# Two graph layers in one block, with half-precision splits and attention rows written four node blocks at a time

## The edit

Layers 2 and 3 now run in one block of 26 quads. The scale of layer 3's halves and that of the weighted rows come from bounds (largest weight times row norms; a norm of W1 and the bias) worked out once, in layer 2's second quad. The halves of layer 3 are made from each finished quad of layer 2, over `acc`, and stored to the gather table quad by quad. In layer 3 the exponentials, the weighted rows and their halves are made quad by quad, one quad behind the node steps, and stored; the exponent is taken against the largest `a_src` of the first quad, no more than 1 above and 9 below it, or the general way is taken. The seventh piece buffer, xd, y and the sums move into memory that was free or shared. The attention stage starts with its steps and masks. Core of the diff:

```diff
-SPREAD = 10.0
+UP = 1.0
+DOWN = 9.0
+STEEP = 2.0 ** 60
...
+        halves = {1: wh_line[:, 0:NB * 2 * D].rearrange("p (b k f) -> p b k f", k=2, f=D),
+                  2: acc[:].bitcast(F16).rearrange("p (b k f) -> p b k f", k=2, f=D)}
+        scale_of = {1: unit, 2: unit2}
...
+                            def exponentials(q):
+
+                                a, z, _, _ = of_quad(q)
+                                act.wait_ge(operand_ready, q + 2)
+                                if q:
+                                    act.wait_ge(low_ready, 2 * q)
+                                nc.scalar.activation(e_q[:, 0, a:z], e_arg[:, a:z], ACT.Exp)
+                                nc.scalar.activation(e_q[:, 1, a:z], e_arg[:, a:z], ACT.Exp, scale=0.2).then_inc(e_ready, 1)
+
+                            def high(q, kind):
+                                _, _, _, w = of_quad(q)
+                                blocks = quad_blocks(q)
+                                act.wait_ge(hw_ready, 2 * q + kind + 1)
+                                nc.scalar.copy(half(blocks.start, blocks.stop, kind, 0),
+                                               (lead, hb)[kind][:, w].rearrange("p (k f) -> p k f", f=D)).then_inc(high_ready, 1)
...
                                     act.wait_ge(tr_ps, Q + 1)
-                                    nc.scalar.copy(acc[:, at], bank[4][:, w]).then_inc(nodes_ready, 1)
+                                    if q == 0:
+                                        act.wait_ge(scaled, 8)
+                                    nc.scalar.activation(halves[2][:, blocks, 0, :], bank[4][:, w].rearrange("p (k f) -> p k f", f=D),
+                                                         ACT.Copy, scale=unit2[:, 2:3]).then_inc(hi_ready, 1)
                                     return
+                                if q:
+                                    high(q - 1, 0)
+                                    high(q - 1, 1)
                                 act.wait_ge(stat, NL * q + 3)
                                 nc.scalar.activation(rstd[:, a:z], mv[:, a:z, 1], ACT.Sqrt, bias=eps[:, 0:1], scale=1.0).then_inc(sq, 1)
                                 act.wait_ge(x1T_ps, q + 1)
...
+                            for Q in range(NQ2):
+                                take(Q)
+                            exponentials(NQA - 1)
+                            high(NQA - 1, 0)
+                            high(NQA - 1, 1)
+                            act.wait_ge(last_stored, 32 * NQA)
                     with act.Else():
...
+                            def keep_halves(q):
+
+                                blocks = quad_blocks(q)
+                                sp.wait_ge(nodes_ready, q + 1)
+                                sp.dma_start(ztab[2][blocks.start * P:blocks.stop * P, :].rearrange("(k p) f -> p k f", p=P),
+                                             halves[2][:, blocks, :, :].rearrange("p k h f -> p k (h f)")).then_inc(ztab_out, 16)
+
+                            def keep_weighted(q):
+
+                                blocks = quad_blocks(q)
+                                sp.wait_ge(low_ready, 2 * q + 2)
+                                sp.dma_start(wtab[blocks.start * P:blocks.stop * P, :].rearrange("(k p) f -> p k f", p=P),
+                                             wh_bits[:, blocks, :]).then_inc(table_out, 16)
...
+                            def scale_from(tile, bound, n):
+
+                                nc.vector.tensor_scalar(tile[:, 0:1], bound, 2.0 ** -100, None, ALU.max).then_inc(scaled, 1)
+                                dve.wait_ge(scaled, n + 1)
+                                bits = tile[:].bitcast(I32)
+                                nc.vector.tensor_scalar(bits[:, 1:2], bits[:, 0:1], EXPONENT, None, ALU.bitwise_and).then_inc(scaled, 1)
+                                dve.wait_ge(scaled, n + 2)
+                                nc.vector.tensor_scalar(bits[:, 2:3], bits[:, 1:2], -1.0, float(267 << 23), ALU.mult, ALU.add).then_inc(scaled, 1)
+                                nc.vector.tensor_scalar(bits[:, 3:4], bits[:, 1:2], float(13 << 23), None, ALU.subtract).then_inc(scaled, 1)
...
+                            def bounds():
+
+                                nc.vector.tensor_reduce(bnd[:, 0:1], w0[:, 1, :, :], AX.XY, ALU.max, apply_absolute_value=True)
+                                nc.vector.memset(bnd[:, 1:2], 0.0).then_inc(link, 1)
+                                nc.vector.tensor_reduce(bnd[0:EA1, 2:3], w0e[:, 1, :], AX.X, ALU.max, apply_absolute_value=True)
+                                dve.wait_ge(link, 1)
+                                nc.vector.tensor_reduce(bnd[0:EA1, 1:2], eaT, AX.X, ALU.max, apply_absolute_value=True)
+                                nc.vector.tensor_tensor(hb[:, 0:D], w1[:], w1[:], ALU.mult).then_inc(link, 1)
+                                dve.wait_ge(link, 2)
+                                nc.vector.tensor_scalar(bnd[:, 0:1], bnd[:, 0:1], unit[:, 0:1], 2.0 * LE, ALU.mult, ALU.mult)
+                                nc.vector.tensor_tensor(bnd[0:EA1, 1:2], bnd[0:EA1, 1:2], bnd[0:EA1, 2:3], ALU.mult).then_inc(small_ready, 1)
+                                dve.wait_ge(small_ps, 1)
+                                nc.vector.tensor_reduce(bnd[:, 2:3], bank[6][:, P:2 * P], AX.X, ALU.max).then_inc(operand_ready, 1)
+                                scale_from(unit2, bank[6][:, 0:1], 4)
+                                nc.vector.tensor_reduce(bnd[:, 0:1], bias_row[:], AX.X, ALU.max, apply_absolute_value=True).then_inc(link, 1)
+                                dve.wait_ge(link, 3)
+                                dve.wait_ge(scalar_made, 2)
+                                nc.vector.tensor_tensor(bnd[:, 0:1], bnd[:, 0:1], bnd[:, 3:4], ALU.add).then_inc(link, 1)
+                                dve.wait_ge(link, 4)
+                                scale_from(unit_w, bnd[:, 0:1], 8)
...
-                                if not last:
+                                if k == 1:
                                     mx.then_inc(y_ready, 1)
                                     dve.wait_ge(y_ready, Q + 1)
                                     nc.vector.tensor_copy(feat[:, at], y[:, w])
-                                    nc.vector.tensor_reduce(largest[:, q:q + 1], y[:, w], AX.X, ALU.max, apply_absolute_value=True)
+                                    dve.wait_ge(hi_ready, PC + q + 1)
+                                    nc.vector.scalar_tensor_tensor(out=halves[2][:, blocks, 1, :],
+                                                                   in0=bank[4][:, w].rearrange("p (k f) -> p k f", f=D),
+                                                                   scalar=unit2[:, 2:3], in1=halves[2][:, blocks, 0, :],
+                                                                   op0=ALU.mult, op1=ALU.subtract).then_inc(nodes_ready, 1)
...
+                                                        ).then_inc(operand_ready, 1)
+
+                            def weigh(q):
+
+                                a, z, _, w = of_quad(q)
+                                blocks = quad_blocks(q)
+                                dve.wait_ge(e_ready, q + 1)
+                                nc.vector.tensor_scalar(es_q[:, :, a:z], e_q[:, :, a:z], unit_w[:, 2:3], None, ALU.mult).then_inc(link, 1)
+                                nc.vector.tensor_scalar(ew_q[:, :, a:z], e_q[:, :, a:z], 2.0 ** 14, None, ALU.mult).then_inc(link, 1)
...
+                                                        es_q[:, 0, a:z].unsqueeze(2).to_broadcast([P, z - a, D]), ALU.mult).then_inc(hw_ready, 1)
+                                nc.vector.tensor_tensor(rows, rows, es_q[:, 1, a:z].unsqueeze(2).to_broadcast([P, z - a, D]), ALU.mult
+                                                        ).then_inc(hw_ready, 1)
+                                highs = wh[:, blocks, D:D + 2 * HE + 1:2 * HE].rearrange("p b k -> p k b")
+                                nc.vector.tensor_copy(highs, ew_q[:, :, a:z]).then_inc(link, 1)
+                                dve.wait_ge(link, 5 + 3 * q + 3)
+                                nc.vector.tensor_tensor(wh[:, blocks, HE + D:HE + D + 2 * HE + 1:2 * HE].rearrange("p b k -> p k b"),
+                                                        ew_q[:, :, a:z], highs, ALU.subtract)
+                                for kind in range(2):
+                                    dve.wait_ge(high_ready, 2 * q + kind + 1)
+                                    nc.vector.tensor_tensor(half(blocks.start, blocks.stop, kind, 1),
+                                                            (lead, hb)[kind][:, w].rearrange("p (k f) -> p k f", f=D),
+                                                            half(blocks.start, blocks.stop, kind, 0), ALU.subtract).then_inc(low_ready, 1)
+
...
+                            for Q in range(NQ2 + 1):
```

(130 more changed lines are left out.)

395 lines of the change are left out of this document (169 added, 226 removed).

## What the kernel has to compute

```python
for l in range(3):                                  # 6250 nodes, 128 features, 106250 edges
    m = concatenate([x[src], x[dst], edge_attr]) @ Wm[l].T + bm[l]
    x = leaky_relu(segment_sum(m, dst), 0.01)
x = layernorm(x_in + leaky_relu(x, 0.01))
h = x @ W;  a_src = h @ att_src;  a_dst = h @ att_dst
e = leaky_relu(a_src[src] + a_dst[dst], 0.2)
alpha = exp(e - segment_max(e, dst));  alpha = alpha / segment_sum(alpha, dst)[dst]
out = layernorm(x + segment_sum(alpha * h[src], dst) + bias)
```

## Where the time went without the edit

| | before |
|---|---|
| median of 3 runs | 1740.11 us |
| the profiled execution's own time | 1736.53 us |
| its span in the profile | 1734.8 us |
| TensorE matmul busy | 1490.4 us (86%) |
| VectorE busy | 1159.5 us (67%) |
| ScalarE busy | 818.1 us (47%) |
| GpSimd busy | 1080.4 us (62%) |
| granted TensorE clock, mean | 0.935 |
| DMA moved | 386.66 MB, 223 GB/s |

### Its profile

One profiled execution on the slowest core, in us unless ns is written; L12 is line 12 of the kernel. 1 busy time (PEld: TensorE's weight loads), 2 busy tenths in 40 slices (PEclk: granted clock), 3 DMA queues, 4 the chain that ended last, 5 costly groups with the idle time before them and its releaser, 6 DMA issues. The chain is left out here.

```text
span 1734.8 us, 30377 instructions
## 1 busy us (share of the span) xinstructions
PE 1490.4 (86%) x11511; PEld 1111.2 (64%) x11511; DVE 1159.5 (67%) x2373; ACT 818.1 (47%) x1692; POOL 1080.4 (62%) x970
## 2 busy tenths in 40 slices
PE   5487888988897899999789999996299999999995
PEld 4266677777675555555445555654178888888884
DVE  7788999999996111111123344343889999999996
ACT  3356666666665100000121111111489888888885
POOL 6378888788881477777637777773047666645650
PEclk9789999999998999999889999997599999999998
DMA  5356667676775978888299889872877676766661
GB/s 156 110 188 221 224 243 252 236 254 210 259 246 190 356 237 273 258 259 252 70 344 292 264 265 285 264 214 71 254 233 230 214 213 216 221 199 198 209 195 41
DMA packets 209115, 386.66 MB, mean 223 GB/s; under 512 B 21913, under 2 KB 179559, under 8 KB 203840
## 3 DMA queue, kind: packets, MB, share of 16 engines
q1 hardware_dynamic: 136676, 258.16, 45.4%
q0 software_dynamic: 39584, 107.06, 20.2%
q10 hardware_dynamic: 32700, 19.37, 3.6%
HBM read 299.21 MB, written 85.29 MB: 222 GB/s over the span
## 5 line engine op out<-in xcount | busy, mean ns | idle before, releaser
L1000 POOL DMA_INDIRECT shared<-rows_hi_lo,edge_pairs x432 | 429.6, 995 | 228.3 <-issue 122.3
L1351 PE MATMUL wide<-l_piece,l_x_hi_lo 128*128 128x384 f16 (+1 forms) x2548 | 436.1, 326 | 15.3 <-DMA l_piece<-counts 9.2
L2019 PE MATMUL bank<-att_wh,shared 128*128 128x258 f16 x2352 | 395.2, 274 | 0.0
L2019 PE MATMUL wide<-att_wh,shared 128*128 128x258 f16 x1274 | 335.7, 275 | 39.8 <-DVE shared L1890 35.2
L1351 PEld LDWEIGHTS wide<-l_piece,l_x_hi_lo 128*128 128x128 f16 x2548 | 243.4, 100 | 180.6 <-issue 49.3
L1811 POOL DMA_INDIRECT acc<-weighted_rows,edge_pairs x188 | 220.0, 1170 | 217.3 <-DMA weighted_rows<-att_wh 89.7
L2076 ACT ACTIVATE att_steps<-feat,att_steep_src 128x384 bf16<-128x384 f32 (+1 forms) x637 | 325.8, 589 | 35.0 <-DVE shared L1890 34.5
L896 ACT CAST count_stage<-wide 128x784 f16<-128x784 f32 x296 | 238.7, 813 | 153.5 <-PE wide L821 148.4
L2019 PEld LDWEIGHTS bank<-att_wh,shared 128*128 128x128 f16 x2352 | 230.2, 98 | 30.8
L860 PE MATMUL bank<-zs,count_stage 128*128 128x256 f16 x1813 | 247.1, 279 | 0.3 <-PE bank L838 0.3
L821 PE MATMUL wide<-shared 128*128 128x196 f16 x1184 | 162.0, 264 | 70.2 <-DVE shared L730 67.2
(11 more groups left out here) (267 smaller groups left out, 1831.8 us busy)
## 6 DMA issues: line engine op xcount, KB each, us to landing
l_piece<-counts SPq DMA_DIRECT2D x168, 672.0 KB, 5.0
counts<-count_stage SPq DMA_DIRECT2D x37, 1568.0 KB
shared<-counts SPq DMA_DIRECT2D x84, 672.0 KB, 4.6
shared<-rows_hi_lo,edge_pairs POOLq DMA_INDIRECT x552
weighted_rows<-att_wh SPq DMA_DIRECT2D x7, 906.5 KB, 10.2
rows_hi_lo<-l_x_hi_lo SPq DMA_DIRECT2D x14, 448.0 KB, 6.4
rows_hi_lo<-zs SPq DMA_DIRECT2D x7, 448.0 KB, 2.8
l_piece<-counts SPq DMA_DIRECT2D x14, 224.0 KB, 2.7
```

What stands on the lines that cost most here:

```text
L1000: pool.indirect_dma_start(rows16[:, t, :], None, ztab[l], bass.IndirectOffsetOnAxis(ap=gpairs[:, j, t, 0:1].bitcast(U32), axis=0)).then_in ...
L1351: mm = nc.tensor.matmul(bank[v][:, d0 * P:z * P], x2[:, b, half, :], piece[:, c, 0:z - d0, h * P:(h + 1) * P], start=(b == 0 and half == 0 ...
L2019: mm = nc.tensor.matmul(bank[2 * (d + 1) + kind][:, 0:2 * HE], masks[:, s % NV, kind, d, h, :], wh[:, b, kind * 2 * HE:(kind + 1) * 2 * HE ...
```

## Timing with the edit

New time over old: 0.9874, so faster.

The changed kernel takes 1717.7 us, the median of 4 runs (1712.24 to 1720.04), against 1739.7 us before (4 runs, 1738.91 to 1742.61): a ratio of 0.9874 with a 95% interval of 0.985 to 0.9898. Its profiled execution took 1712.24 us, the fastest of the four, with a span of 1710.5 us and a mean granted clock of 0.945 (before: 1734.8 us and 0.935), so the 24.3 us between the spans are a little more than the 22.0 us between the medians.

The account below looks back on a forecast made before the run. TensorE was taken to set the pace in layers 2 and 3 and in attention, with its waits between stages to be cut. 12 + 16 - 2 - 5 = 21 us won, so 1719 us, range 1706 to 1732.

Parts of the forecast that it names:

- First step: End of layer 2 into layer 3: of about 16.8 us in which TensorE stands, 12 us won.
- Second step: Ahead of attention: VectorE's weighted-row passes leave the path, shortening TensorE's waits for masks; 16 us won.
- Third step: Costs: bounds hold up layer 2's second quad, 2 us; added weighting work in layer 3, 0.4 us a quad, 5 us.
- The rival: Layer 3: weighting sits between node sums and h, TensorE waits 3.5 us more in twelve quads; 1756 us; chance slower 0.06.

## Looking back

### Why the prediction was right

The time was forecast as 1719 us, with a range of 1706 to 1732, and came out as 1717.7. The direction and the total were right; inside the sum three terms were off in ways that cancelled: 12 us forecast at the end of layer 2 were 16.2, 16 us around attention were 7.1, and 2 us for the bounds were nothing that shows. That the total fits to about 1 us is luck.

**The main cause.** The 22 us come for the larger part from the boundary between layers 2 and 3, where one block lets the next layer's products and, above all, its reads of counts start ahead of the end of the layer before. With this half of the change alone (one block, the halves from a bound; the weighting put back into attention) the kernel took 1720.4 us in each of two measurements, beside 1735.6 and 1738.1 us before: 15 and 18 us won. In the trace the stretch from the last edge sums of layer 2 to those of layer 3's second quad fell from 61.3 to 45.1 us. Two runs took the 16.2 us apart. With the halves made after the layer, in chunks, behind the last quad's node steps, the stretch was 50.4 us: 5.3 us belong to making the halves quad by quad and to the products that can then start at once. With, besides, the count reads of layer 3's first quad held back to the end of layer 2, it was 59.25 us: 8.8 us belong to counts that one block lets SyncE fetch across the boundary. The last 2.1 us to 61.3 are what is left for the chain of the maximum and the step from block to block; this remainder is a difference of traces, no run took it apart. The whole times leave the size of the boundary's share less sharp. The kernel with the reads held back, in which some 14 of these 16.2 us are undone, took 1725.9 us, a ratio of 0.9935 (0.9914 to 0.9956) to before, where the changed kernel has 0.9874 and 0.9889: that is 8 to 11 us undone, about half of the win, with intervals that leave room for several more.

**First step: 12 us won where layer 2 ends.** The step added the stretch from the last quad's sums to layer 3's first product (12.3 us) and a wait for counts (4.5 us), and took off 3 us for node steps and more for the gathered rows. It measured 16.2 us. The mechanism was only half named. The wait for counts at 895.40 was counted as a term of its own, and not read as what it was, the mark of a stream that had run dry: DMA moved 52 and 20 GB/s in the 28 us ahead of the boundary and 338 GB/s behind it. Nor was the clock counted: the fourteen products behind the wait took 4.64 us at a granted clock of 0.50, and fourteen take 2.44 us now, 2.2 us that came on top of the wait. The wait for gathered rows came as forecast (3.4 and 0.9 us ahead of the last edge sums of the second quad).

**Second step: 16 us won ahead of attention.** This is the term that was mis-sized most. The two waits inside attention's first quad went, and with them a spell of 3.5 us behind the second wait (1266.33 to 1269.86) in which the products took twice as long: attention got 7.9 us shorter, where 4.7 had been counted. But the first product came only 6.2 us earlier after the small block began, and the end of layer 3 got 7.0 us longer, not 4, so the sum is 7.1 us. The step saw that the first counts and the a_dst row would stay; it did not ask in which order they are sent. VectorE stood 15.3 us for the first counts, which were issued behind 2944 KB of the row. With those sent behind the counts the wait was 3.8 us, the first product came 11.5 us earlier, and the kernel took 1708.1 us instead of 1715.4. Of the 7.0 us at the end of layer 3 (6.5 in the second profile), 4.2 are the weighting of the last two quads (they go when the weighting is put back: 23.6 us instead of 27.8, the mean of two). Some 2.6 stay without it; VectorE stood 6.0 us, not 3.4, from its last instruction of the layer to the next block. That the emptied block of layer 3, which is still passed, causes this was not tried.

**Third step: bounds 2 us, layer 3 5 us.** The bounds cost nothing that shows: layer 2 took 301.2, 301.6 and 301.8 us. VectorE's long pass over the edge sums (6.67 us) ran while TensorE was in the first quad, before anything waited for it. In the rest of layer 3 the two profiles of the changed kernel are 4.3 and 0.0 us above the one before. Beside the kernel that has all but the weighting (272.2 and 270.2 us) they are 6 to 12 us above, so the weighting does cost TensorE time there, in waits ahead of the linear step (15.7 instead of 12.6 us) and of the turn of the rows (1.0 to 5.5 us in the five profiles of kernels with the weighting there, none in the two without); the kernel before had a pass for the largest value in the same place, and paid 16.3 us ahead of the linear step. That the end of this pass is what makes layer 3 without the weighting 6 to 8 us shorter than before fits these waits, but no run tried it alone. The 5 us stood for the right thing, and lie at the upper end of what was paid against before.

**The rival.** That the weighting would sit in the chain from node sums to h and hold TensorE 3.5 us more a quad did not come: its waits ahead of the turn of the rows were 7.1 us in all. The room for it is seen in layer 3's middle, where VectorE is busy 29.75 of 60 us with the weighting.

**What the second half is worth.** Set against the kernel with the weighting put back, by the stretches of the traces: 8.8 and 6.4 us won around attention, 4.2 lost at the end of layer 3 and about 9 in the rest of it, some 2 us net, by the means of two profiles each. By the medians 3 to 5 us. Both say that it is the small part, where the prediction had it as 16 us gross, 11 net. It looks larger from the other side: the kernel in which some 14 us of the boundary's win are undone and the weighting is kept as changed is still 12 us below the one before (1725.9 and 1738.1 us), with 2.1 us of that at the boundary. So its size stays open between some 3 and 10 us.

### What to carry to other kernels

Ask at a stage boundary not only what each engine waits for but what it may not yet issue: a DMA rate that falls to nothing ahead of a boundary and jumps to its highest behind it is work that was held back, and here it was worth more than the start of the products beside it (8.8 us against 5.3). When work is taken off the path, look at which transfer it covered and what was queued ahead of that transfer, for that wait becomes the new path. Unchanged stretches differ by several microseconds from profile to profile, so a second profile of the same kernel is worth having before terms of that size are believed.

### What the runs showed that was not expected

VectorE waited 15.3 us for 672 KB of counts while DMA moved 242 to 456 GB/s, in slices of 1.75 us: the transfer was late for the larger part because 2944 KB lay ahead of it on the same queue (3.8 us of wait were left with the order turned round). Exp and Sqrt now take turns in layer 3, and ScalarE loads a table at each turn:

```profile
1172.83 1.28 ACT L1119 ACT_TABLE_LOAD   x1
...
1185.66 1.28 ACT L1078 ACT_TABLE_LOAD   x1
```

There are 22 of them between 900 and 1180 us where there was 1 before, 28 us of ScalarE's time, and TensorE's wait ahead of the linear step did not grow against before (15.7 and 16.3 us); ScalarE is busy only 16.50 of 60 us there. Layer 2 came out between 300.3 and 305.6 us over the eight profiles. Two profiles of one kernel agree there within 0.5 us (301.6 and 301.8 for the changed one, 305.0 and 304.6 with the weighting put back), though the code of layer 2 is the same in both, so this is not chance from profile to profile alone. The rest of layer 3, with the weighting in it, came out between 277.0 and 283.0 us, and 4.3 us apart for one kernel. What sets these spreads stays open.
